# A two-sided mixing kernel on 2048x2048 planes: diagonal blocks as full squares, strips with eight consecutive rows in a partition

## What was changed

Diagonal blocks are mixed and loaded as full 256x256 squares. Nothing of them is turned back: the square's own rows are all stored direct, by the 16-DMA pieces of GpSimd that pair blocks use, each after the diagonal term of its two units has been added. `store_strips`, `store_piece` on ScalarE's queue and `turn_back_below` are gone, with the matching semaphores. For all blocks, a strip's partition s now holds rows 8s to 8s+7 of the 256 instead of rows s, s+32, ..., s+224; VectorE's turns therefore write and read the block's side with a step of eight elements inside a 32-wide square.

```diff
-STRIP_DMAS = SB * 2 * 16
-DIAG_STRIP_DMAS = (SB - ROWS_PIECE // 32) * 2 * 16
+STRIP_DMAS = C * 16
...
         def channel_dram(t, at_block, c):
             r, s = at_block
-            return t[c, bass.ds(s * B, B), bass.ds(r * B, B)].rearrange("(b s) r -> s b r", s=32)
+            return t[c, bass.ds(s * B, B), bass.ds(r * B, B)].rearrange("(s b) r -> s b r", s=32)
...
-        def unit_side(t, base, k, c0):
+        def unit_side(t, base, k):
 
             lo = unit_cols(k)
-            return t[base:base + H, lo:lo + UNIT].rearrange("p (m s) -> p m s", s=B)[:, :, c0:]
+            return t[base:base + H, lo:lo + UNIT].rearrange("p (m s b) -> p m b s", b=SB, s=32)
...
-            def load_strips(at_block, par, diag):
-                if not diag:
-                    for c in range(C):
-                        sp.dma_start(channel_side(UPPER, par, c), channel_dram(x, at_block, c)).then_inc(turned_loaded[par], 16)
-                    return
-                for b in range(SB):
-                    w = strip_width(diag, b, 1)
-                    for h in range(2):
-                        sp.dma_start(strip_side(UPPER, par, b, h, w), turned_dram(x, at_block, b, h, w)).then_inc(turned_loaded[par], 16)
+            def load_strips(at_block, par):
+                for c in range(C):
+                    sp.dma_start(channel_side(UPPER, par, c), channel_dram(x, at_block, c)).then_inc(turned_loaded[par], 16)
...
-            def diagonal_block_stores(p, par):
+            def diagonal_block_stores(p):
                 here = place(pool, p, True)
-                pool.wait_ge(taken, p * UNITS + (UNITS - 2 + FREE))
-                store_strips(here, par, range(SB), True)
+                for kk in range(PIECES):
+                    pool.wait_ge(taken, p * UNITS + (2 * kk + 2 + FREE))
+                    store_piece(here, kk)
...
             def evacuate_block(p, par, diag=False, next_diag=False, last=False):
...
-                        slot, pieces = (k // 2) % 2, p * 2 + k // 4
-                        if not diag:
-                            wait_if(act, direct_stored[slot], pieces * PIECE_STORES)
-                        elif first_diag and k < 4:
-                            act.wait_ge(direct_stored[slot], ALL_DIRECT)
-                        else:
-                            act.wait_ge(diagonal_stored[slot], (pieces - PAIR_BLOCKS * PIECES // 2) * PIECE_DMAS)
+                        wait_if(act, direct_stored[(k // 2) % 2], (p * 2 + k // 4) * PIECE_STORES)
                         wait_if(act, taken, p * UNITS + k)
...
-                    if diag and k % 2 == 0:
-                        if k > 0:
-                            store_diagonal_piece(p, k // 2 - 1)
-                        elif not first_diag:
-                            store_diagonal_piece(p - 1, PIECES - 1)
...
-                v.transpose(unit_side(mixed_flat, UPPER, k, c0).rearrange("p m (b s) -> p m b s", s=32),
-                            unit_strips(UPPER, par, k, c0 // 32)).then_inc(turned_ready, 1)
+                v.transpose(unit_side(mixed_flat, UPPER, k), unit_strips(UPPER, par, k)).then_inc(turned_ready, 1)
...
-                return v.transpose(unit_strips(LOWER, par, k, 0),
-                                   unit_side(result, LOWER, k, 0).rearrange("p m (b s) -> p m b s", s=32))
+                return v.transpose(unit_strips(LOWER, par, k), unit_side(result, LOWER, k))
...
+            def finish_diagonal(p, par, last=False):
+                for k in range(UNITS):
+                    dve.wait_ge(evacuated, p * UNITS + (k + 1 + FREE))
+                    add_diagonal(p, k)
+                    ahead(p, par, k, last)
```

More of the change, by code:

```diff
@@ L49 @@
 PAIR_BLOCKS = BLOCKS - DIAG_BLOCKS
-ROWS_PIECE = 2 * M_UNIT * Q
 FREE = 2
@@ L203, in program @@
         direct_stored = [sem(f"direct_stored{k}") for k in range(2)]
-        diagonal_stored = [sem(f"diagonal_stored{k}") for k in range(2)]
         turned_stored = [sem(f"turned_stored{k}") for k in range(2)]
@@ L222, in place, with direct_dram, piece_side @@
             return r, r if diag else eng.snap(eng.to_reg(s))
-        def first_col(diag, kk):
-            return kk * ROWS_PIECE if diag else 0
-        def direct_dram(t, at_block, kk, rr, diag):
+        def direct_dram(t, at_block, kk, rr):
             r, s = at_block
-            c0 = first_col(diag, kk)
-            return t[:, bass.ds(r * M_BLOCK + kk * 2 * M_UNIT, 2 * M_UNIT), rr, bass.ds(s * B + c0, B - c0)]
-        def piece_side(t, base, kk, rr, diag):
+            return t[:, bass.ds(r * M_BLOCK + kk * 2 * M_UNIT, 2 * M_UNIT), rr, bass.ds(s * B, B)]
+        def piece_side(t, base, kk, rr):
             slot = kk % 2
[L235 to L248, removed]
+            return t[base + rr:base + H:Q, slot * PIECE:(slot + 1) * PIECE].rearrange("p (m s) -> p m s", s=B)
         def channel_dram(t, at_block, c):
             r, s = at_block
-            return t[c, bass.ds(s * B, B), bass.ds(r * B, B)].rearrange("(b s) r -> s b r", s=32)
+            return t[c, bass.ds(s * B, B), bass.ds(r * B, B)].rearrange("(s b) r -> s b r", s=32)
         def channel_side(base, par, c):
@@ L277, in wait_if, with load_rows @@
                 eng.wait_ge(semaphore, value)
[L279 to L287, removed]
+        def load_rows(eng, at_block, kk, rr):
+            eng.dma_start(piece_side(mixed_flat, LOWER, kk, rr),
+                          direct_dram(x_m, at_block, kk, rr)).then_inc(direct_loaded[kk % 2], 16)
         block = ctx.enter_context(nc.Block())
@@ L336, in _ @@
                 for rr in range(Q):
-                    load_rows(sp, first, kk, rr, False)
+                    load_rows(sp, first, kk, rr)
             sp.wait_ge(tables_summed, 1)
             sp.wait_ge(along_ready, 4)
-            load_strips(block_of(1, False), 1, False)
+            load_strips(block_of(1, False), 1)
             def strips_after(p, par, diag=False):
@@ L345, in strips_after @@
                 sp.wait_ge(turned_ready, p * UNITS + UNITS)
-                load_strips(then, par, diag)
+                load_strips(then, par)
             with sp.Fori(0, PAIR_BLOCKS // 2 - 1) as i:
@@ L357, in _, with store_piece @@
         def _(pool):
-            def store_row_channels(at_block, kk, cs):
+            def store_piece(at_block, kk):
                 r, s = at_block
-                for c in cs:
+                for c in range(C):
                     rows = out_m[c, bass.ds(r * M_BLOCK + kk * 2 * M_UNIT, 2 * M_UNIT), :, bass.ds(s * B, B)]
@@ L391, in block_stores @@
                     pool.wait_ge(evacuated, p * UNITS + (2 * kk + 2 + FREE))
-                    store_row_channels(here, kk, range(C))
+                    store_piece(here, kk)
             block_stores(0, 0, first=True)
@@ L401, in _ @@
             with pool.Fori(PAIR_BLOCKS // 2, BLOCKS // 2) as i:
-                diagonal_block_stores(i * 2, 0)
-                diagonal_block_stores(i * 2 + 1, 1)
+                diagonal_block_stores(i * 2)
+                diagonal_block_stores(i * 2 + 1)
             for slot in range(2):
-                pool.wait_ge(diagonal_stored[slot], ALL_DIAGONAL)
                 pool.wait_ge(direct_stored[slot], ALL_DIRECT)
-                pool.wait_ge(turned_stored[slot], PAIR_BLOCKS // 2 * STRIP_DMAS + DIAG_BLOCKS // 2 * DIAG_STRIP_DMAS)
+                pool.wait_ge(turned_stored[slot], PAIR_BLOCKS // 2 * STRIP_DMAS)
         @block.scalar
@@ L483, in evacuate_block @@
                             if k < 4:
-                                load_rows(act, here, k // 2 + 2, rr, diag)
+                                load_rows(act, here, k // 2 + 2, rr)
                             else:
-                                load_rows(act, following, k // 2 - 2, rr, next_diag)
+                                load_rows(act, following, k // 2 - 2, rr)
                     if k == 1 and isinstance(p, int) and p < 2:
@@ L503, in evacuate_block @@
                     for m in range(M_UNIT):
-                        lo, c0 = unit_cols(k) + m * B, first_col(diag, k // 2)
-                        one = nc.scalar.activation(result[:, lo + c0:lo + B], banks[:, m, c0:], ACT.Identity,
+                        lo = unit_cols(k) + m * B
+                        one = nc.scalar.activation(result[:, lo:lo + B], banks[:, m, :], ACT.Identity,
                                                    bias=per_row_now[:, par, k * M_UNIT + m:k * M_UNIT + m + 1])
                     one.then_inc(evacuated, 1)
-                    if diag and k % 2 == 0:
-                        if k > 0:
-                            store_diagonal_piece(p, k // 2 - 1)
-                        elif not first_diag:
-                            store_diagonal_piece(p - 1, PIECES - 1)
             evacuate_block(0, 0)
@@ L579, in _, with mix_block @@
             nc.tensor.matmul(psum[UPPER:P, 7, 0:1], const_diag_mix, col(20, VP), start=True, stop=True).then_inc(tables_summed, 1)
```

(60 more changed lines are left out.)

29 lines of the change are left out of this document (7 added, 22 removed).

## The computation

```python
h = group_norm(x)                      # 8 groups of 2 channels, over all pixels
y[o, i, j] = sum_c W8[c, o] * h[c, i, j] + sum_c W6[c, o] * h[c, j, i] \
           + row_term[o, i] + col_term[o, j] + (i == j) * diag_term[o, i] + const[o]
out = x + y
```

## The kernel as it stood

| | |
|---|---|
| median of 3 runs | 3330.83 us (3315.04 to 3334.93) |
| the profiled execution | 3320.98 us, its span 3319.3 us |
| mean granted TensorE clock | 0.745 |
| TensorE, VectorE, ScalarE, GpSimd busy | 58%, 51%, 38%, 43% |
| HBM read, written | 545.59 MB, 268.44 MB |

### Its profile

How to read it: one execution, slowest core, us unless ns; L and a number is a source line. 1 busy time by engine, 2 the same in 40 slices (tenths; PEclk the granted TensorE clock), 3 DMA queues, 4 the chain that set the end, 5 groups by cost and what they waited for, 6 DMA issues and landing times.

```text
span 3319.3 us, 30618 instructions
## 1 busy us (share of the span) xinstructions
PE 1941.6 (58%) x5594; PEld 708.3 (21%) x5594; DVE 1706.3 (51%) x2150; ACT 1254.5 (38%) x2840; POOL 1441.0 (43%) x2340
## 2 busy tenths in 40 slices
PE   6666666676646556646565656665656565345433
PEld 0000000122212222222222222222222222222222
DVE  7777777555534445545454445555545553223331
ACT  4666666623222323323332333323333333223222
POOL 0000000027747667756665667666766664100011
PEclk7667676677778778878787778878877787667667
DMA  9999999979999999999999999999999989777787
GB/s 406 422 421 421 421 421 421 357 149 227 196 205 227 242 212 239 234 203 225 233 218 214 246 205 247 231 221 228 244 241 241 229 206 219 130 152 128 129 133 101
DMA packets 570167, 817.20 MB, mean 246 GB/s; under 512 B 173582, under 2 KB 476686, under 8 KB 537230
## 3 DMA queue, kind: packets, MB, share of 16 engines
q1 hardware_dynamic: 195856, 409.30, 38.4%
q0 software_dynamic: 183808, 248.99, 32.5%
q10 hardware_dynamic: 190334, 157.36, 25.1%
HBM read 545.59 MB, written 268.44 MB: 245 GB/s over the span
## 4 chain that ended last, share of the span: by engine, by line
DMA 39%; issue 21%; ACT 14%; PE 14%; ACTq 9%; POOL 2%; POOLq 1%; DVE 0%; SPq 0%; DVEq 0%
DMA out<-result 15%; DMA mixed_in<-in_x 13%; PE psum L592 11%; DMA turned<-in_x 11%; ACT result L505 8%; ACTq L286 7%; ACT mixed_in L435 6%; PE psum L598 2%; ACTq L282 2%; POOL out L363 1%; POOLq L363 1%; ACT mixed_in L430 0%; ACTq L420 0%; PE psum L575 0%; PE psum L573 0%
## 5 line engine op out<-in xcount | busy, mean ns | idle before, releaser
L592 PE MATMUL psum<-mixed_in,mix 128*128 128x512 f32 (+3 forms) x2304 | 1267.2, 706 | 1112.2 <-ACT result L505 575.9
L363 POOL DMA_DIRECT2D out<-result x1792 | 1119.8, 625 | 1202.3 <-ACT result L505 1008.5
L505 ACT ACTIVATE result<-psum,per_row_now 128x256 f32<-128x256 f32 (+3 forms) x2304 | 829.9, 471 | 1680.9 <-issue 1085.8
L787 DVE STREAM_TRANSPOSE turned<-result 64x2048 f32<-64x2048 f32 x224 | 516.0, 2303 | 1024.6 <-ACT result L505 690.8
L592 PEld LDWEIGHTS psum<-mixed_in,mix 128*128 128x128 f32 x2304 | 535.6, 246 | 1736.2 <-issue 1695.0
L688 DVE STREAM_TRANSPOSE mixed_in<-turned 64x2048 f32<-64x2048 f32 (+3 forms) x288 | 613.2, 2130 | 9.2 <-PE psum L598 1.9
L538 PE MATMUL psum<-turned,result 128*32 128x512 f32 x2048 | 423.0, 915 | 218.5 <-DMA turned<-in_x 218.5
L642 DVE BATCH_NORM_STATS2 result<-turned 128x6 f32<-128x512 f32 x640 | 394.7, 679 | 0.0
L367 POOL DMA_DIRECT2D out<-turned x448 | 264.8, 592 | 189.5 <-issue 154.3
L598 PE MATMUL psum<-along_now,spread 96*128 96x512 bf16 (+3 forms) x1152 | 281.1, 367 | 0.0
L430 ACT ACTIVATE mixed_in<-turned 128x2048 bf16<-128x2048 f32 x96 | 183.3, 1910 | 229.8 <-DMA turned<-in_x 229.8
(11 more groups left out here) (96 smaller groups left out, 149.7 us busy)
## 6 DMA issues: line engine op xcount, KB each, us to landing
turned<-in_x SPq DMA_DIRECT2D x256, 1024.0 KB, 14.2
turned<-in_x SPq DMA_DIRECT2D x480, 256.0 KB, 17.9
mixed_in<-in_x ACTq DMA_DIRECT2D x472, 256.0 KB, 12.5
out<-result POOLq DMA_DIRECT2D x1792, 64.0 KB, 9.9
out<-turned POOLq DMA_DIRECT2D x448, 256.0 KB, 11.6
out<-result ACTq DMA_DIRECT2D x32, 256.0 KB, 9.9
turned<-in_x SPq DMA_DIRECT2D x32, 192.0 KB, 13.5
mixed_in<-in_x ACTq DMA_DIRECT2D x32, 192.0 KB, 12.5
```

The lines of the kernel that those rows point to most:

```text
L363: pool.dma_start(rows.rearrange("m q s -> q m s"), slot.rearrange("p (m s) -> p m s", s=B)).then_inc(direct_stored[kk % 2], 16)
L505: one = nc.scalar.activation(result[:, lo + c0:lo + B], banks[:, m, c0:], ACT.Identity, bias=per_row_now[:, par, k * M_UNIT + m:k * M_UNIT ...
L592: nc.tensor.matmul(banks[j], mix[:, :], mixed_flat[:, lo:lo + BANK].rearrange("p (m s) -> p m s", s=B)[:, :, c0:], start=True, stop=False, ...
L787: return v.transpose(unit_strips(LOWER, par, k, 0), unit_side(result, LOWER, k, 0).rearrange("p m (b s) -> p m b s", s=32))
```

## On the chip

Change in run time: +0.54%.

The changed kernel takes 3338.21 us (median of 38 runs, 3311.05 to 3359.31), the kernel before 3319.78 us (median of 38 runs beside them). The ratio is 1.0054, 95% interval 1.004 to 1.0068: a small loss, where 80 us of gain were forecast. The profiled execution has a span of 3323.7 us, some 13 us under the median.

A forecast was written before the change was run, and what follows sets the result against it. Diagonal blocks were taken as bound by transfers at the pair blocks' 229 GB/s: 55 us each, 440 for eight, plus 2 a block and 5 for the tail, about 460; 3331 less 80 gives 3250 us, range 3150 to 3370.

The forecast's parts named there:

- 80 us saved in the diagonal stage: Diagonal stage, eight blocks: about 460 us instead of 542; faster by over 1% with a chance of 0.74.
- The stage before: Old diagonal blocks: small packets at 129 GB/s wait for a chain from evacuation to freed slot; 68 us a block.
- 55 us a block: Diagonal blocks: 12.6 MB each in 1 KB rows at the pair blocks' 229 GB/s, 440 us for eight.
- 2 us for the wait on the two result slots: Diagonal blocks: each piece waits for the store before last, so 2 us a block were added.
- The issue of sixteen stores: Diagonal blocks: GpSimd issues 16 stores in 9.87 us, 40 us a block, counted as a bound below 55.
- both are hard limits which open together: Diagonal stage, theory B: engines' time and slot chain both limit; cut strips plus half loads moved gain at least 40 us.
- The order of rows: counted as zero: Pair blocks, all 28: new row order keeps packets and bytes; effect unknown, counted zero, range widened both ways.
- The feared side: Pair blocks: turns slow from 2.3 to 4.6 us, VectorE becomes the bound, 3390 us; slower by over 1%: 0.14.

## Afterwards

### Why the prediction was wrong

**What was said.** The forecast was 3250 us: 80 us saved in the diagonal stage, nothing gained or lost in the pair blocks. It was 3338 us beside 3320 before, 0.54% slower.

**The stage before: right in the main.** It was said to be bound by a chain, evacuate, add, issue, land, free the slot, and not by bytes. The engines were busy 0.76 of it at 137 GB/s, and it took 67.8 us a block. In the chain of waits of 350 us of that stage the landing of direct stores has 29% and ScalarE's issues 21%; row loads, which the forecast did not name, have another 17.5%.

**The step that failed: 55 us a block, from 12.6 MB at the 229 GB/s of the pair blocks, with 2 us for the wait on the two result slots.** A block took 70.3 us over the whole stage. Both terms were wrong, and the second decides. The issue of sixteen stores had been held against the block as a throughput, 40 us, and set aside as lower than 55. It is a leg of a loop. One trip of a result slot is 11.7 us for two evacuations with four load issues between them, 1.5 until the diagonal is added, 11.9 for sixteen store issues and 9.7 until the last of them has landed, 34.7 us in the mean of 24 pieces. Each of these slots was filled again within 0.2 us of that landing. A block makes two trips one after the other, and that is 69 us.

**The rate failed too.** The average rate was carried to another mix of transfers: with the DMA engines 0.97 busy the changed kernel moved 181 GB/s, and the most that any run moved with all bytes kept was 196, at 0.99. At 196 a block's 12.6 MB take 64 us, not 55. Engine time per 256 KB, worked out from each queue's share, was 27 us for direct stores, 21.8 for row loads, 18.8 for strip loads, and about 10.4 (an estimate) for the stores of turned strips, the cheap kind that a diagonal block lacks. For one block the first three add up to 67.7 us, but that is the share times the pace and no limit: with half of the row loads moved from ScalarE's queue to SyncE's, the same bytes took 65.9 us a block, and a direct store took 23 us of engine time per 256 KB.

**The main cause of the measured outcome.** The full squares' stores go through the slot loop of 34.7 us, twice a block, so a block takes 69 to 70 us, a little more than the 67.8 that it took before. Runs that changed one leg each show it. With the strips of the diagonal blocks cut to an eighth the engines were only 0.77 busy, and a block still took 69.1 us (3322 us in all, 16 less by the medians, 22 by the ratios). With half of the row loads moved to SyncE's queue, all bytes kept, the trip fell to 32.2 us and the kernel gained 36 us by the ratios. With half of the stores left out it took 3231 us, 100 less by the ratios, although that takes hardly more engine time off a block than the strips did (17 us against 14); 5.6 us less issue in each of 16 trips is 89 of these 100 us.

The load on the DMA engines counts as well, through the legs of the loop: the last store of a piece landed 9.7 us after the issue, 7.5 with the strips cut, 11.1 with half of the row loads moved. With stores in four large DMAs the issue fell to 2.3 us, but the landing rose to 16.7, TensorE waited 132 us of 350 for row loads in place of 51, and nothing was gained (3348 us). How far the chain alone could be shortened before the engines' time stops it stays open; with all bytes no run went under 65.9 us a block. That both are hard limits which open together, as was forecast for half of the row loads moved and the strips cut, did not come out: cutting the strips gave 18 us there, not 40. Going back to the old order of rows with full squares measured 1.0084 against the kernel before, so the full squares cost about 28 us.

**The order of rows: counted as zero, perhaps a small gain.** With the new order the pair blocks ended between 2757 and 2779 us in nine traces, with the old order at 2777 (the kernel before) and 2786. All four kinds of transfers landed sooner than with full squares in the old order (strips 16.6 us against 19.5). By the ratios it is worth about 10 us, with intervals that overlap. Why consecutive rows are moved sooner was not tried.

**The feared side: its mechanism came, its price did not.** The turns did slow down with the step of eight elements, to 3.87 us and not 4.6. VectorE was busy 1270 of 1500 us in the pair blocks, just under the bound; TensorE's weight loads waited 85 us of these 1500 for a turn, 10 before, and the pair blocks did not get longer. The Trainium skill, "SBUF — State Buffer", section "Door 1: The DMA port swizzle", says that SBUF is read in lines of 16 bytes, that each access to a new line costs extra, and that a stride is free up to four fp32 elements. The trace agrees in direction: a step of eight took a turn from 2.30 to 3.87 us.

**Range.** 3150 to 3370 us held the 3338, but the forecast of a gain was wrong. The 55 us a block should have been held against the time of a slot's trip, leg by leg, twice a block.

### What to carry to other kernels

Before bytes are moved from one stage to another, work out the engine time of each kind of transfer from its queue's share and its count; an average GB/s belongs to its mix. Such a sum gives back share times pace, so that it meets the measured pace is no proof of a limit. A run of DMA issues between two uses of a buffer is latency in that buffer's loop, times the trips, even where the issuing engine is far from busy. When one cost is removed and nothing moves, compare the legs of the loop in both traces: another leg may have grown.

### What the runs showed of the hardware

- Stores of 1 KB rows cost more engine time than loads of them, by either queue tried: 27 us per 256 KB from GpSimd in DMAs of 64 KB, 33.5 from GpSimd in DMAs of 256 KB, about 32.6 from SyncE, against 18.8 to 21.8 for loads. The same form is not the same in every run: the 27 was 28.5 with the strips cut and 23 with half of the row loads moved.
- A piece's landing depends on traffic of other queues: with the strips cut, the direct stores landed in 4.5 us in place of 7.7. The Trainium skill, "DMA: Bandwidth & Descriptors", section "SWDGE vs HWDGE vs iDMA", says that inside an engine software and hardware transfers have queues of their own which are served in turn; the 4.5 and 7.7 us agree with that, and no run here shows the turns themselves.
- A hardware queue's issuing is work in series: with all loads of a diagonal block on SyncE, an issue took 1.6 us in the mean, 32 of them 51 us of a block's 75, and the kernel lost 28 us on the changed one though ScalarE had been freed.
- A VectorE transpose of 64x2048 float32 takes 2.3 us with one side in runs of 32 elements, and 3.87 us where it steps by eight; reading and writing with the step cost the same (3.875 and 3.871).
